# Who writes the two copies of the normalised q: one GpSimd instruction in place of one on VectorE and one on GpSimd

## The chip, the cores and the metric

The kernel runs on one core of one Trainium2 chip. The metric is the device time of one execution in microseconds (us), lower is better. Three runs of the kernel before gave 2298.14, 2298.34 and 2299.81 us.

## The reference

The layer is multi-query attention on a residual branch, with a bias made by a small MLP from relative positions. x is 16 batches of 512 rows of 512 numbers, there are 16 heads of 64, and one k and one v are shared by all heads.

```
xn = ln(x, g_norm)
q  = (xn @ Wq) split into 16 heads of 64
k, v = xn @ Wkv, with one null key and one null value ahead of them
q  = q / |q| * q_scale          # per row and head: the part that the change is about
k  = k / |k| * k_scale
sim  = 8 * q @ k^T + bias + causal and padding mask
out  = softmax(sim) @ v
x + ln(out @ Wout, g_out)
```

## The kernel before

**Tiles and steps.** A tile is 128 rows of x; a batch has four (j = 0 to 3), and there are 64. Tile j attends to (j + 1) x 128 keys, so widths grow from 128 to 512 and then fall back with the next batch. Each tile is cut into 16 steps h, one for each head. `run` (L202) walks all tiles and steps; batches 1 to 14 are a loop of the hardware whose body is one batch (four tiles, 64 steps).

**Pipeline.** Every engine walks the same steps, and the order of the work on each engine is the order in which the code issues it. In the tile's own steps the scores of head h are made (PE, L450 and L451), VectorE (DVE) adds the bias and takes the maximum (L751), and ScalarE (ACT) takes the exponential (L563). Eight steps later PE transposes that head's probabilities (L417), even heads are copied from PSUM by ACT (L504) and odd ones by DVE (L676), and at h = 0, 4, 8, 12 PE multiplies four heads by v (L432), which needs both copies. The 16 MATMULs or fewer of that product are one group here.

**Around the end of a tile.** At h = 15 DVE takes the statistics of the previous tile's output (L736 to L740) and makes z from them (L743), which frees the PSUM bank m1. At h = 1 of the next tile PE transposes the normalised x into m1 (L352), ACT takes the high half (L509), DVE at h = 2 the low half (xT_l, L236), and at h = 3 PE transposes the null probabilities (L360) and projects k and v.

**The normalised q.** PE makes q for the next tile at h = 5 to 9. ACT copies it to q_raw (L529) and squares it, DVE sums the squares (L680), and GpSimd (POOL) raises them to the power -1/2 (rnorm, L809). Then the four heads of group i are scaled by rnorm at step NORM_AT[i] = 10, 11, 14 and, in the next tile, 2. The product is wanted twice: PE transposes 128 columns at once (L392, at steps QT_AT[i] = 13, 15 and, in the next tile, 2 and 4), and both halves of the 128 rows that come out hold the same q, for the high and low part of k. So q_norm is [128, 8, 2, 64], a ring of eight heads with two copies each. DVE writes copy 0 (L716, semaphore q_norm_done) and POOL copy 1 (L828, semaphore q_norm_twice). Before it transposes a group PE waits for both, and ACT waits for both before it overwrites q_raw.

**What GpSimd does beside it.** At h = 0, 4, 8, 12 it waits for the reciprocal sums (rden, DVE L767), scales the null probabilities (L816) and then four heads of probabilities by rden in two instructions (L819) of 2 x 128(j + 1) elements in a row. All that is not told here stands in its queue in this order: at h = 2 L819 of h = 0 and then L828 of i = 3; at h = 10 and 11 L828 of i = 0, L809, L828 of i = 1, and then the null scores (L842, L844); at h = 14 L828 of i = 2, and at h = 15 o_rs (L852).

**Where DVE has L716 in its order.** In a step, after the low halves of L236, the copy L676 and the norms, and ahead of L736 and of L751. So the scores of the step always wait behind it.

Of the kernel before, what the change touches and what calls it, by code (L numbers as in the profile page):

```python
# [22 lines left out]
def cond_attention_kernel(nc, x, cond, mask, g_norm, wq, wkv, q_scale, k_scale, null_bias,  # L23
# [6 lines left out]
    P = 128  # L30
# [34 lines left out]
    with ctx:  # L65
# [3 lines left out]
        def sem(name):  # L69
            return ctx.enter_context(nc.semaphore(name))  # L70
# [61 lines left out]
        k_hl_lo, k_norm2c_done, k_rnorm_done = sem("k_hl_lo"), sem("k_norm2c_done"), sem("k_rnorm_done")  # L132
        q_norm_twice, oT_used = sem("q_norm_twice"), sem("oT_used")
        q_made, q_sq, norm2_done = ([sem(f"{n}{i}") for i in range(2)] for n in ("q_made", "q_sq", "norm2_done"))
# [44 lines left out]
        def need(eng, semaphore, value):  # L179

            if not isinstance(value, int) or value > 0:
                eng.wait_ge(semaphore, value)
# [112 lines left out]
        def _(pe):  # L295
# [47 lines left out]
            def piece(b, j, h):  # L343
# [38 lines left out]
                for i in range(4):  # L382
                    if h == QT_AT[i] and real(b, j, QT_TILE[i]):
                        V = tile_of(*where(b, j, QT_TILE[i]))
                        need(pe, q_norm_done, 4 * V + i + 1)
                        need(pe, q_norm_twice, 4 * V + i + 1)
                        if i == 0:
                            need(pe, k_hl_lo, V + 1)
                        else:
                            need(pe, qTl_ready, 4 * V + i)  # L390
                        for k in range(4):
                            last = nc.tensor.transpose(m0[:, k * P:(k + 1) * P], q_norm[:, (i * 4 + k) % 8].rearrange("p a d -> p (a d)"), ident[:])  # L392
                        last.then_inc(qT_made, 1)
# [63 lines left out]
        def _(act):  # L457
# [39 lines left out]
            def step(b, j, h):  # L497
# [26 lines left out]
                for half, bank in ((0, m1), (1, m0)):  # L524
                    if up and h == Q_DONE[half]:
                        need(act, q_made[half], U + 1)
                        need(act, q_norm_done, 4 * U - 2 + 2 * half)
                        need(act, q_norm_twice, 4 * U - 2 + 2 * half)
                        nc.scalar.activation(q_raw[:, half * HALF:(half + 1) * HALF], bank[:], ACT.Copy).then_inc(q_copied[half], 1)  # L529
# [44 lines left out]
        def _(dve):  # L574
# [76 lines left out]
            def step(b, j, h):  # L651
# [50 lines left out]
                if up and h == KT_AT + 1:  # L702
# [5 lines left out]
                    nc.vector.tensor_scalar(hm[DH:P, :], mask_u8[DH:P, uj * P:(uj + 1) * P], 1.0, -MASKED, ALU.subtract, ALU.mult).then_inc(kTl_ready, 1)  # L708
                for i in range(4):
                    if h == NORM_AT[i] and real(b, j, NORM_TILE[i]):  # L710
                        vb, vj = where(b, j, NORM_TILE[i])
                        V = tile_of(vb, vj)
                        need(dve, rnorm_done, 2 * V + i // 2 + 1)
                        need(dve, qT_made, 4 * V + i - 1)
                        slot = slice(4 * (i % 2), 4 * (i % 2) + 4)
                        nc.vector.tensor_tensor(q_norm[:, slot, 0, :], q_raw[:, 4 * i * DH:4 * (i + 1) * DH].rearrange("p (a d) -> p a d", d=DH),  # L716
                                                rnorm[:, vj % 2, 4 * i:4 * i + 4].unsqueeze(2).to_broadcast([P, 4, DH]), ALU.mult).then_inc(q_norm_done, 1)
                if real(b, j, 2):
# [62 lines left out]
        def _(pool):  # L781
# [20 lines left out]
            def step(b, j, h):  # L802
# [18 lines left out]
                for i in range(4):  # L821
                    if h == NORM_AT[i] and real(b, j, NORM_TILE[i]):
# [4 lines left out]
                        slot = slice(4 * (i % 2), 4 * (i % 2) + 4)  # L827
                        nc.gpsimd.tensor_tensor(q_norm[:, slot, 1, :], q_raw[:, 4 * i * DH:4 * (i + 1) * DH].rearrange("p (a d) -> p a d", d=DH),  # L828
                                                rnorm[:, vj % 2, 4 * i:4 * i + 4].unsqueeze(2).to_broadcast([P, 4, DH]), ALU.mult).then_inc(q_norm_twice, 1)
                if up and h == KV_AT + 2:  # L830
# [51 lines left out]
```

## Time and profile before

| | |
|---|---|
| median of three runs | 2298.34 us |
| span of the profiled execution | 2295.6 us, 2.7 below the median (its own time is not listed apart) |
| PE, DVE, ACT, POOL busy | 90%, 78%, 58%, 53% of the span |
| chain that ended last | PE 66%, issue 12%, DVE 11%, POOL 8% |
| one turn of the loop (a batch) | 136.0 us |

Busy time is an average over a batch whose tiles have different limits. The chain goes back from the last instruction to whatever released each one; "issue" in it is time in which an engine waited for nothing that the profile shows. Each turn of the loop repeats within 0.1 us, so one turn, from 1052.3 us on, can be read for all.

### The profile page before, as it was taken

What the parts mean: (1) busy time and instruction counts of PE and PEld (TensorE: products, weight loads), DVE (VectorE), ACT (ScalarE), POOL (GpSimd) and SP (SyncE); (2) the same over time, 40 slices, a digit from 0 to 9 for tenths busy, and PEclk for the clock granted to TensorE, in tenths of its full rate; (3) what the DMA queues carried; (4) which work ended last, traced back from release to release, by engine and by line L of the source; (5) the groups of instructions that cost most, each with busy time, mean ns of one, the idle gap of its engine ahead of it and who ended that gap; (6) DMA issues with size and microseconds to landing.
All of it is one profiled execution on the core that took longest, in us unless ns stands there. A gap on an engine that the chain in (4) does not pass through costs nothing.

```text
span 2295.6 us, 48570 instructions
## 1 busy us (share of the span) xinstructions
PE 2068.4 (90%) x12600; PEld 1575.9 (69%) x12600; DVE 1801.9 (78%) x5399; ACT 1341.5 (58%) x4101; POOL 1227.2 (53%) x1552
## 2 busy tenths in 40 slices
PE   4589999999999999899999989999998999999997
PEld 1367777767767777677767767776776767777775
DVE  6478887877878788787878878787887878878785
ACT  2166565656656666565656656565665656656564
POOL 0055565565555556555555646555555555655553
PEclk9799999999999999999999999999999999999999
DMA  4200000000000000000000000000000000000000
GB/s 130 89 1 21 20 11 22 20 12 20 21 12 20 22 20 12 20 21 12 20 15 17 21 21 11 22 20 13 20 21 12 20 22 20 12 20 21 11 15 15
DMA packets 28513, 49.82 MB, mean 22 GB/s; under 512 B 4369, under 2 KB 6929, under 8 KB 28193
## 3 DMA queue, kind: packets, MB, share of 16 engines
q1 hardware_dynamic: 28192, 46.07, 6.2%
q8 instruction: 138, 2.26, 0.4%
q14 instruction: 183, 1.49, 0.2%
HBM read 29.24 MB, written 16.82 MB: 20 GB/s over the span
## 4 chain that ended last, share of the span: by engine, by line
PE 66%; issue 12%; DVE 11%; POOL 8%; DMA 1%; ACT 1%; SPq 1%; DVEq 1%; POOLq 0%; ACTq 0%
PE bank L432 12%; PE bank L339 10%; PE bank L341 9%; PE bank L340 9%; PE bank L417 8%; PE bank L450 6%; POOL probs L819 5%; PE bank L451 5%; DVE probs L751 4%; PE bank L392 3%; POOL rnorm L809 2%; DVE xT_l L236 1%; DVE probs L676 1%; DVE q_norm L716 1%; DVE q_l L236 1%
## 5 line engine op out<-in xcount | busy, mean ns | idle before, releaser
L563 ACT ACTIVATE probs<-probs,neg_max 128x512 f32<-128x512 f32 (+3 forms) x1024 | 575.8, 562 | 620.4 <-DVE neg_max L751 607.1
L751 DVE CUSTOM_DVE_ANT_0 probs<-bank,bias,neg_null_s 128x512 f32<-128x512 f32 (+3 forms) x1024 | 557.8, 545 | 312.1 <-PE bank L451 197.4
L819 POOL TENSOR_TENSOR probs<-probs,rden 128x1024 f32<-128x1024 f32 (+3 forms) x512 | 647.8, 1287 | 0.0
L417 PE MATMUL bank<-ident,probs 128*128 128x128 f32 x2560 | 458.2, 277 | 59.5 <-issue 36.2
L816 POOL TENSOR_TENSOR null_p<-null_e,rden 128x12 f32<-128x12 f32 x256 | 53.9, 210 | 751.7 <-DVE rden L767 751.6
L417 PEld LDWEIGHTS bank<-ident,probs 128*128 128x128 f32 x2560 | 316.0, 141 | 131.3 <-issue 95.1
L432 PE MATMUL bank<-probs,v 128*64 128x256 f32 x2560 | 347.4, 402 | 28.4 <-issue 28.4
L504 ACT ACTIVATE probs<-bank 128x512 f32<-128x512 f32 (+3 forms) x512 | 217.4, 425 | 202.8 <-PE bank L432 195.1
L450 PE MATMUL bank<-k_hl,q_hh 128*128 128x256 f32 (+2 forms) x768 | 297.6, 388 | 0.0
L432 PEld LDWEIGHTS bank<-probs,v 128*64 128x64 f32 x2560 | 171.3, 141 | 155.8 <-issue 106.7
L809 POOL TENSOR_TENSOR rnorm<-norm2c,neg_half 128x8 f32<-128x8 f32 x128 | 219.4, 1714 | 77.8 <-DVE norm2c L684 77.8
L451 PE MATMUL bank<-k_hm,q_l 128*128 128x256 f32 (+2 forms) x768 | 259.8, 338 | 0.0
L676 DVE COPY probs<-bank 128x512 f32<-128x512 f32 (+3 forms) x512 | 245.1, 479 | 1.8 <-PE bank L417 1.7
L339 PE MATMUL bank<-wq_h,xT_h 128*128 128x512 f32 x512 | 224.5, 438 | 5.9 <-DVE null_pT L236 5.5
L339 PE MATMUL bank<-wo_h,oT_h 128*128 128x512 f32 x512 | 228.4, 446 | 0.0
L236 DVE TENSOR_TENSOR q_l<-bank,q_hh 64x512 fp32r<-64x512 f32 x256 | 173.9, 679 | 46.7 <-issue 41.9
L450 PEld LDWEIGHTS bank<-k_hl,q_hh 128*128 128x128 f32 x768 | 144.7, 188 | 88.5 <-issue 68.5
L340 PE MATMUL bank<-wq_l,xT_h 128*128 128x512 f32 x512 | 203.1, 397 | 0.0
L341 PE MATMUL bank<-wq_h,xT_l 128*128 128x512 f32 x512 | 203.1, 397 | 0.0
L341 PE MATMUL bank<-wo_h,oT_l 128*128 128x512 f32 x512 | 201.6, 394 | 0.0
L340 PE MATMUL bank<-wo_l,oT_h 128*128 128x512 f32 x512 | 201.2, 393 | 0.0
L563 ACT ACTIVATION_READ_ACCUMULATOR probs<-probs,neg_max 128x1 f32 x1024 | 191.9, 187 | 0.0
(135 smaller groups left out, 3885.2 us busy)
## 6 DMA issues: line engine op xcount, KB each, us to landing
x_in<-in_x SPq DMA_DIRECT2D x64, 256.0 KB, 2.8
out<-y SPq DMA_DIRECT2D x64, 256.0 KB, 2.7
probs<-bias_table SPq DMA_DIRECT2D x4, 1024.0 KB, 9.5
probs<-in_L_cond_Wq SPq DMA_DIRECT2D x1, 2048.0 KB, 13.2
probs<-in_L_cond_Wout SPq DMA_DIRECT2D x1, 2048.0 KB, 14.9
bias<-in_L_cond_w SPq DMA_DIRECT2D x1, 1024.0 KB, 9.0
mask_u<-in_mask_BxS_bf SPq DMA_DIRECT2D x16, 64.0 KB, 2.9
bias<-in_L_cond_b SPq DMA_DIRECT2D x2, 256.0 KB, 6.1
```

What stands on the lines that cost most here:

```text
L339: nc.tensor.matmul(dst, a_h, b_h, start=first, stop=False)
L340: nc.tensor.matmul(dst, a_h, b_l, start=False, stop=False)
L341: return nc.tensor.matmul(dst, a_l, b_h, start=False, stop=last)
L417: last = nc.tensor.transpose(pT_bank[hh % 2][:, k * P:(k + 1) * P], probs[:, hh, k * P:(k + 1) * P], ident[:])
L432: last = nc.tensor.matmul(o_bank[i * DH:(i + 1) * DH, 0:2 * P], v[:, k, :], probs[:, TR + i:TR + PR:2, k * P:(k + 1) * P], start=(k == 0), ...
L450: nc.tensor.matmul(bank[:, 0:n], q_hh[:, h, :], hl, start=True, stop=False)
L451: nc.tensor.matmul(bank[:, 0:n], q_l1[:, h, :], hm, start=False, stop=True).then_inc(scores_made, 1)
L563: nc.scalar.activation(probs[:, e, 0:n], probs[:, e, 0:n], ACT.Exp, bias=neg_max[:, ej % 2, e:e + 1], scale=-1.0, accum_out=sums[:, ej % 2 ...
L676: nc.vector.tensor_copy(probs[:, TR + hh % PR, 0:n], pT_bank[1][:, 0:n]).then_inc(pT_odd, 1)
L751: nc.vector.tensor_tensor_reduce(out=probs[:, h, 0:n], in0=score_bank[(j * H + h) % SR][:, 0:n], in1=bias[:, h, S - n:S], scale=-1.0, scal ...
L809: nc.gpsimd.tensor_tensor(rnorm[:, uj % 2, part], norm2c[:, uj % 2, part], neg_half[:, 0:8], ALU.pow).then_inc(rnorm_done, 1)
L819: nc.gpsimd.tensor_tensor(probs[:, lo:lo + 2, 0:n], probs[:, lo:lo + 2, 0:n], rden[:, qj % 2, lo:lo + 2].unsqueeze(2).to_broadcast([P, 2, ...
```

## The change

DVE's instruction is dropped. POOL's instruction writes [4 heads, 2 copies, 64], reading q_raw with a step of zero over the copies and rnorm with a step of zero over the copies and the 64 columns. The semaphore q_norm_twice goes, and with it one wait on PE and one on ACT.

```diff
@@ PE, ahead of the transposes of a group (L385) @@
                         need(pe, q_norm_done, 4 * V + i + 1)
-                        need(pe, q_norm_twice, 4 * V + i + 1)
@@ ACT, ahead of the copy to q_raw (L527) @@
                         need(act, q_norm_done, 4 * U - 2 + 2 * half)
-                        need(act, q_norm_twice, 4 * U - 2 + 2 * half)
@@ DVE (L709) @@
-                for i in range(4):
-                    if h == NORM_AT[i] and real(b, j, NORM_TILE[i]):
-                        vb, vj = where(b, j, NORM_TILE[i])
-                        V = tile_of(vb, vj)
-                        need(dve, rnorm_done, 2 * V + i // 2 + 1)
-                        need(dve, qT_made, 4 * V + i - 1)
-                        slot = slice(4 * (i % 2), 4 * (i % 2) + 4)
-                        nc.vector.tensor_tensor(q_norm[:, slot, 0, :], q_raw[:, 4 * i * DH:4 * (i + 1) * DH].rearrange("p (a d) -> p a d", d=DH),
-                                                rnorm[:, vj % 2, 4 * i:4 * i + 4].unsqueeze(2).to_broadcast([P, 4, DH]), ALU.mult).then_inc(q_norm_done, 1)
@@ POOL (L828) @@
-                        nc.gpsimd.tensor_tensor(q_norm[:, slot, 1, :], q_raw[:, 4 * i * DH:4 * (i + 1) * DH].rearrange("p (a d) -> p a d", d=DH),
-                                                rnorm[:, vj % 2, 4 * i:4 * i + 4].unsqueeze(2).to_broadcast([P, 4, DH]), ALU.mult).then_inc(q_norm_twice, 1)
+                        heads = q_raw[:, 4 * i * DH:4 * (i + 1) * DH].rearrange("p (a d) -> p a d", d=DH)
+                        nc.gpsimd.tensor_tensor(q_norm[:, slot, :, :], heads.unsqueeze(2).to_broadcast([P, 4, 2, DH]),
+                                                rnorm[:, vj % 2, 4 * i:4 * i + 4].unsqueeze(2).unsqueeze(3).to_broadcast([P, 4, 2, DH]),
+                                                ALU.mult).then_inc(q_norm_done, 1)
```

## Rows read from the trace of the kernel before

**Rows 1.** The page: busy time by engine, and the chain that ended last.

```profile
PE 2068.4 (90%) x12600; PEld 1575.9 (69%) x12600; DVE 1801.9 (78%) x5399; ACT 1341.5 (58%) x4101; POOL 1227.2 (53%) x1552
...
PE 66%; issue 12%; DVE 11%; POOL 8%; DMA 1%; ACT 1%; SPq 1%; DVEq 1%; POOLq 0%; ACTq 0%
```

**Rows 2.** One turn of the loop: stretch, its length, busy us by engine.

```profile
1188.30:1324.30 136.00, 126.16 (x782) 96.94 (x781) 109.35 (x333) 82.20 (x255) 76.44 (x97) 0.99 0.06 18
```

**Rows 3.** Groups of instructions by line: busy us, mean ns | idle before, releaser.

```profile
L751 DVE CUSTOM_DVE_ANT_0 probs<-bank,bias,neg_null_s 128x512 f32<-128x512 f32 (+3 forms) x1024 | 557.8, 545 | 312.1 <-PE bank L451 197.4 <-PE bank L417 94.0 <-issue 2.5
...
L716 DVE TENSOR_TENSOR q_norm<-q_raw,rnorm 128x256 f32<-128x256 f32 x256 | 178.7, 699 | 0.8
...
L828 POOL TENSOR_TENSOR q_norm<-q_raw,rnorm 128x256 f32<-128x256 f32 x256 | 180.0, 703 | 1.6 <-PE bank L392 1.5
...
L819 POOL TENSOR_TENSOR probs<-probs,rden 128x512 f32<-128x512 f32 x128 | 134.4, 1072 | 0.0
L819 POOL TENSOR_TENSOR probs<-probs,rden 128x256 f32<-128x256 f32 x128 | 75.9, 614 | 0.0
```

**Rows 4.** Tile q_norm, the instructions of L716: duration ns min/median/max, first and last start.

```profile
L716 DVE TENSOR_TENSOR q_norm<-q_raw,rnorm x256: 404/426/1569, 120.0 to 2241.7; 128x256 f32<-128x256 f32 x128
```

**Rows 5.** Timeline, tile 2 to 3: start, length, engine, idle before [releaser].

```profile
1152.32 1.52 PE L432 MATMUL bank<-probs,v 128*64 128x256 f32 x12 [0.99 <-issue]
...
1149.65 1.56 DVE L716 TENSOR_TENSOR q_norm<-q_raw,rnorm 128x256 f32<-128x256 f32 x1
1151.14 0.60 DVE L751 CUSTOM_DVE_ANT_0 probs<-bank,bias,neg_null_s 128x384 f32<-128x384 f32 x1
1151.67 0.54 DVE L676 COPY probs<-bank 128x384 f32<-128x384 f32 x1
...
1158.28 1.45 DVE L716 TENSOR_TENSOR q_norm<-q_raw,rnorm 128x256 f32<-128x256 f32 x1
1159.40 0.80 POOL L828 TENSOR_TENSOR q_norm<-q_raw,rnorm 128x256 f32<-128x256 f32 x1
1159.65 0.74 DVE L751 CUSTOM_DVE_ANT_0 probs<-bank,bias,neg_null_s 128x512 f32<-128x512 f32 x1
1161.14 0.63 PE L392 MATMUL bank<-ident,q_norm 128*128 128x128 f32 x4 [0.22 <-DVE q_l L236]
```

**Rows 6.** Timeline, end of tile 1.

```profile
1116.77 0.29 PE L451 MATMUL bank<-k_hm,q_l 128*128 128x256 f32 x1
1116.90 1.00 DVE L716 TENSOR_TENSOR q_norm<-q_raw,rnorm 128x256 f32<-128x256 f32 x1
...
1117.83 0.47 DVE L751 CUSTOM_DVE_ANT_0 probs<-bank,bias,neg_null_s 128x256 f32<-128x256 f32 x1
1118.74 0.62 PE L432 MATMUL bank<-probs,v 128*64 128x256 f32 x3 [0.54 <-issue]
```

**Rows 7.** Timeline, tile 0 to 1.

```profile
1088.02 0.28 PE L451 MATMUL bank<-k_first,q_l 128*128 128x128 f32 x1
...
1088.22 0.80 DVE L716 TENSOR_TENSOR q_norm<-q_raw,rnorm 128x256 f32<-128x256 f32 x1
...
1088.95 0.34 DVE L751 CUSTOM_DVE_ANT_0 probs<-bank,bias,neg_null_s 128x128 f32<-128x128 f32 x1
...
1091.50 0.63 PE L352 MATMUL bank<-ident,x_norm 128*128 128x128 f32 x4 [0.70 <-DVE y L743]
```

**Rows 8.** Timeline, start of tile 0 (after the turn of the loop).

```profile
1201.88 0.61 POOL L828 TENSOR_TENSOR q_norm<-q_raw,rnorm 128x256 f32<-128x256 f32 x1
...
1202.59 0.63 PE L392 MATMUL bank<-ident,q_norm 128*128 128x128 f32 x4 [0.71 <-issue]
```

**Rows 9.** Timeline, the steps 2 to 4 of tile 1 and of tile 2.

```profile
1096.91 0.48 DVE L751 CUSTOM_DVE_ANT_0 probs<-bank,bias,neg_null_s 128x256 f32<-128x256 f32 x1 [0.31 <-PE bank L417]
...
1124.75 0.80 POOL L828 TENSOR_TENSOR q_norm<-q_raw,rnorm 128x256 f32<-128x256 f32 x1
...
1126.46 0.60 PE L392 MATMUL bank<-ident,q_norm 128*128 128x128 f32 x4
```

More of the change, by code:

```diff
@@ L132, in cond_attention_kernel @@
         k_hl_lo, k_norm2c_done, k_rnorm_done = sem("k_hl_lo"), sem("k_norm2c_done"), sem("k_rnorm_done")
-        q_norm_twice, oT_used = sem("q_norm_twice"), sem("oT_used")
+        oT_used = sem("oT_used")
         q_made, q_sq, norm2_done = ([sem(f"{n}{i}") for i in range(2)] for n in ("q_made", "q_sq", "norm2_done"))
```

## The prediction

> **What bounds the kernel now.** I read the page first. PE is busy 90% and carries 66% of the chain that ended last; DVE is busy 78% and has 11% of the chain, POOL 53% and 8% [rows 1]. That says: mostly PE, but something else holds it now and then. A turn of the loop lasts 136.0 us, of which PE is busy 126 [rows 2]. Then I read the groups. DVE's main instruction L751 has 312 us of idle time ahead of it, nearly all ended by PE [rows 3], so through most of a tile DVE waits for PE, and time taken off it there is worth nothing. Last I went through one turn in the timeline and asked at each hole in PE which engine's work had just ended. In the middle of tiles there are none that DVE makes. They stand where one tile passes into the next: DVE has there, beside its steady work, the output's statistics, z, the low half of x and two of the four L716. PE waits for DVE's copies ahead of L432 (0.99 us in tile 2, 0.54 in tile 1) [rows 5, 6], for z ahead of L352 (0.70) [rows 7] and for the low half of q ahead of L392 (0.22) [rows 5]. So the question is where the sixteen L716 of a batch stand, and what POOL's longer instruction meets.
>
> **What is removed.** 256 L716 with 178.7 us of busy time, 699 ns each in the mean [rows 3], though the fastest takes 404 and the median 426 ns [rows 4]. Some are stretched. The one at 1158.28 lasts 1.45 us and ends at 1159.73, just after POOL's scaling of probabilities has ended (L828 starts behind it at 1159.40); the one at 1149.65 lasts 1.56 us [rows 5]. Both read two tiles in SBUF while POOL works. I therefore take each L716 at what it holds up, from its start to the start of the L751 behind it, and not at its width.
>
> The Trainium skill, SBUF — State Buffer, section "SBUF: two separate sides", says that a DVE instruction with two SBUF inputs and a GpSimd instruction that reads SBUF exclude one another for a whole instruction. The two long L716 look like that. By width alone (0.41 us each) the sum would be some 30 us smaller than mine below, and by the rule it is mine.
>
> Group by group, in one batch:
>
> - Groups i = 0 and 1 (steps 10 and 11, eight per batch): in the middle of a tile, where DVE comes to wait for PE anyway [rows 3]. Worth 0 to 0.4 us each; I take 0, since PE has no hole there.
> - Group 2 (step 14), tile 2: L716 starts at 1149.65 and L751 at 1151.14, so 1.49 us. The copy L676 that PE's L432 waits for stands right behind. PE itself is ready 0.99 us or a little more earlier; the rest is given back at the next holes, since z, the exponential of step 0, the high half of x on ACT and the low half on DVE follow in a chain that begins with L751, and PE's L360 waits for its end. Taken: 1.49.
> - Group 2, tile 1: L716 at 1116.90, L751 at 1117.83. The scores that this L751 reads come from L451, 1116.77 + 0.29 = 1117.06 [rows 6], so it can start at 1117.10. Taken: 0.73.
> - Group 2, tile 0: L716 at 1088.22, L751 at 1088.95; its scores are there at 1088.02 + 0.28 = 1088.30 [rows 7]. Taken: 0.65, of which PE has a hole of 0.70 ahead of L352 to give.
> - Group 2, tile 3: the turn of the loop follows at once, and holds all engines longer than this. Taken: 0.
> - Group 3 (step 2) in tile 3: 1158.28 to 1159.65, 1.37 us, but PE's hole behind it is small: 0.22 us by the row, and about 0.39 by the distance of the neighbouring MATMULs' starts (the matmuls' ends are modelled, and overlap). Taken: 0.39.
> - Group 3 in tiles 1 and 2: PE's L392 starts without a wait [rows 9], and in tile 1 DVE's L751 of step 3 waits for PE (0.31) [rows 9]. Taken: 0.
>
> Sum: 1.49 + 0.73 + 0.65 + 0.39 = 3.26 us per batch, x 16 = 52.2 us.
>
> **What is added.** POOL's L828 has the same q_raw, but writes and walks 512 elements in a row in place of 256. The trace has no such instruction. Below: as now, 0.61 us (if the second copy were free). Above: twice the 0.80 that it takes when DVE disturbs it [rows 5], 1.6 us. The nearest rows are L819's: 256 elements in 614 ns, 512 in 1072 [rows 3], and an undisturbed L828, whose runs are of 64, costs what L819 with 256 costs [rows 3, 8]. So I take 0.61 + 0.46 = 1.07 us, 0.46 more, 7.3 us more of POOL per batch: 76.4 becomes about 81 to 84 of 132, as the disturbances by DVE (mean 703 ns [rows 3] against 0.61 us alone [rows 8]) go.
>
> Who waits for it? Behind it in POOL's queue stand L809 and the null scores (step 11) and the copy of v (step 3); with POOL busy 53% [rows 1] its idle time ahead of the next L816 takes this up. Ahead of it the scaling L819 waits for DVE's rden, which moves forward with DVE. PE waits for it at L392. For groups 0 to 2 that comes three or four steps after it, and a step is 136.0 / 64 = 2.1 us. Group 3 has two steps:
> - tile 0: L828 ends at 1201.88 + 0.61 = 1202.49, and L392 starts at 1202.59, after 0.71 us of idle [rows 8]. POOL is last already. The whole 0.46 us is lost, in 15 of 16 batches (the first has no tile before): 6.9 us.
> - tile 3: L828 starts at 1159.40 and moves with DVE by 1.49 to 1157.91, ends at 1158.98; L392 moves by 1.49 + 0.39 from 1161.14 to 1159.26 [rows 5]. 0.28 us are left, 0.1 of them for the handing over. Nothing lost, but near.
> - tile 2: 1124.75 + 1.07 = 1125.82 against 1126.46 [rows 9]. Nothing lost. Tile 1 has a narrower scaling before it and more room.
>
> The waits taken from PE and ACT: these engines have had their semaphore already in nearly all cases; 0.
>
> **Sum.** 52.2 - 6.9 = 45.3 us. The profiled span of 2295.6 becomes 2250.3, and with the 2.7 us by which the median stands above the span, 2253. With 0.61 us for L828 nothing is lost in tile 0: 2246. With 1.6 us tile 0 loses 0.99 x 15 = 15 us and tile 3 0.35 x 16 = 6: 2267. Its own range: 2240 to 2267.
>
> **Rivals.**
> *Only the first hole closes.* Behind L432 ACT's queue, in order, or the POOL instruction that now lasts longer and keeps DVE's small instructions of step 15 waiting, becomes the last, and z and the low half of x come as late as now. Then only the idle ahead of L432 and L392 goes: 0.99 + 0.54 + 0.22 = 1.75 us (tile 0 next to nothing), x 16 = 28, less 6.9: 2277. For it: L716 itself shows that such stretching happens. Against it: ACT waits for DVE's L751 at these places, so it has room. 0.15.
>
> *DVE was worth more.* The L716 of the tile ends (half of them) hold 178.7 - 128 x 0.41 = 126 us if those in the middle are short ones; if PE can use half of what I left out (126 - 52 = 74, so 37) the time is 2216. For it: the turn of the loop and the groups taken at 0. Against: PE shows no hole there. Half-way, 2225, I still take in. 0.10.
>
> *PE bound, nothing shows.* If the holes are only the order in which PE sets its own work, the change is hidden: 2298. Against it two of the holes name DVE as what ended them [rows 5, 7]. 0.04.
>
> *Slower: q_norm comes too late at every tile's start.* One instruction on the slower engine in place of two side by side, and PE's L392 of step 4 waits for it. With a length d, tile 0 loses d - 0.61, tile 3 d - 1.25 and tile 2 d - 1.61; this eats the 3.26 us at d = 2.24 us, and at 2.9 us costs 2.0 us per batch, 32 us in all: 2330. For it: POOL is last in tile 0 already. Against: no plain multiply of POOL's costs over 2 us for 512 elements; it would need twice the time of L819. 0.06.
>
> The Trainium skill, GPSIMD Engine Reference, section "8. Key points", speaks against the change: "For elementwise work, the DVE is structurally ~2× faster." The fastest L716 against a POOL instruction of the same size is 404 ns [rows 4] to 0.61 us [rows 8], so 1.5 times here. By the rule's factor from 404 ns an estimate for 512 elements would be near 1.6 us, which is the upper end above, and not slower than before.
>
> **How the numbers follow.** Forecast 0.65, the rivals 0.15, 0.10, 0.04, 0.06. A measurement of this kernel tells about 0.2% (4.6 us) from no change. Faster is the forecast and the first two rivals, 0.90; same 0.04; slower 0.06. The range goes from 2225 to 2280: it holds the forecast's own range, the first rival and part of the second.
>
> **What would show it.** L716 gone, and DVE busy about 98 us per batch in place of 109. POOL's instruction near 1.07 us with 512 elements. A turn of the loop near 133.2 us. The holes ahead of L432 in tiles 1 and 2 gone or under 0.2 us. The hole ahead of L392 in tile 0 longer by 0.46, ended by POOL. In the middle of tiles DVE's idle time grows by what it no longer does. I am wrong if L828 takes over 1.6 us, if the holes ahead of L352 and L360 are as long or longer with ACT or POOL last, or if the turn of the loop stays over 135.

## The result, and the profile after

The changed kernel takes 2275.16 us (median of 4 runs, 2274.07 to 2278.43) against 2298.24 for the kernel before (4 runs, 2296.19 to 2299.81): a ratio of 0.9905, interval 0.9891 to 0.9919. It is 23 us faster. The forecast was 45 us (2253 us). The profiled execution took 2274.86 us, with a span of 2272.8. Two executions in a slower state (8326 us of fill256 below, 3322 us of the kernel before beside it) are left out of all ratios.

The page: busy time by engine, and the chain that ended last. It answers to [rows 1].

```profile
PE 2069.2 (91%) x12600; PEld 1578.0 (69%) x12600; DVE 1691.9 (74%) x5143; ACT 1335.0 (59%) x4101; POOL 1286.2 (57%) x1552
...
PE 68%; issue 11%; POOL 10%; DVE 9%; DMA 1%; SPq 1%; ACT 1%; DVEq 0%; POOLq 0%; ACTq 0%
```

DVE has 256 instructions and 110 us less, POOL 59 us more, and POOL has gained share in the chain while DVE has lost it. The groups by line, answering to [rows 3], with PE's projection of k, v and q (L339) and DVE's form of what was L751 (now L740):

```profile
L740 DVE CUSTOM_DVE_ANT_0 probs<-bank,bias,neg_null_s 128x512 f32<-128x512 f32 (+3 forms) x1024 | 560.4, 547 | 369.9 <-PE bank L450 212.5
...
L818 POOL TENSOR_TENSOR q_norm<-q_raw,rnorm 128x512 f32<-128x512 f32 x256 | 266.9, 1043 | 0.8 <-PE bank L391 0.7
...
L339 PE MATMUL bank<-wq_h,xT_h 128*128 128x512 f32 x512 | 224.3, 438 | 12.1 <-DVE null_pT L236 10.4
```

DVE's idle time ahead of the scores' instruction rose from 312 to 370 us: more than half of the 110 us that DVE no longer works turned into waiting for PE at this one line. POOL's instruction takes 1043 ns in the mean. The last row holds a wait that was not in my sum: 10.4 us in which PE waited for DVE's copy null_pT, against 5.5 us before. The duration of POOL's instruction hardly varies, by the rows of the tile q_norm (ns min/median/max), which answer to [rows 4]:

```profile
L818 POOL TENSOR_TENSOR q_norm<-q_raw,rnorm x256: 1036/1042/1050, 120.3 to 2221.7; 128x512 f32<-128x512 f32 x128
```

A stretch of 134 us in the loop, answering to [rows 2] (its turn is 134.45 us):

```profile
1040.00:1174.00 134.00, 125.59 (x780) 97.15 (x780) 102.48 (x316) 81.86 (x254) 80.11 (x96) 0.99 0.05 18
```

DVE is busy 102.5 us here, where about 98 were forecast. Part of the gap is a price of POOL's longer instruction. DVE's write of the mask for the new keys used to fall clear of POOL's multiply in three tiles of four. Now POOL's multiply lies across it in three of four, and it lasts longer (ns min/median/max, before and after; the same write in tile 0, into k_first, goes from a median of 224 to 1037 ns):

```profile
L708 DVE TENSOR_SCALAR k_hm<-mask_u x48: 223/224/469, 142.1 to 2228.4; 64x128 fp32r<-64x128 uint8 x48
L706 DVE TENSOR_SCALAR k_hm<-mask_u x48: 224/683/866, 142.9 to 2207.7; 64x128 fp32r<-64x128 uint8 x48
```

Together that is 1.8 us of DVE a batch. It falls in the middle of tiles, where no step of the table below shows a cost.

**Where the time came from.** I cut the turn at the start of each step's last scores MATMUL (L451 before, L450 after) and took each step's mean over batches 2 to 13. Of 64 steps, 52 differ by 0.02 us or less (together -0.04). The rest (us; "2, 15" is from step 15's cut on in tile 2, and so on):

```
tile, step               before   after    diff    forecast
0,15 + 1,0  (group 2)     3.12     2.75   -0.36    -0.65
1,15        (group 2)     2.33     1.80   -0.53    -0.73
2,15        (group 2)     3.44     2.43   -1.01    -1.49
3,3         (group 3)     3.29     2.87   -0.42    -0.39
1,4                       2.36     2.72   +0.36     0
2,4                       1.97     2.30   +0.34     0
3,15 + 0,0 to 0,3        15.93    16.03   +0.10    +0.46
turn                    136.01   134.45   -1.56    -2.80
```

Fourteen turns at 1.56 us are 21.8 us, and the two spans differ by 22.8. The turns aren't as alike as I wrote ahead of the prediction ("within 0.1 us"): those of the kernel before last from 134.7 to 137.1 us. The rows of group 2, of step 3,3 and of step 4 repeat to 0.03 us in batches 2 to 13, and step 0,3 to 0.05 us before and 0.13 after. All that varies by more than this lies from 3,15 to 0,2. From 3,15 to 0,3 single turns take 15.4 to 16.5 us before and 15.2 to 17.3 after. So the +0.10 of that row is within its scatter; its step 0,3 alone, where PE waits for POOL, grew from 4.04 to 4.26 us, +0.22.

Three things are off: group 2 brought 1.90 us where 2.87 were expected, 0.70 us were lost in two steps where nothing was expected, and tile 0 cost less than said (0.22 for 0.46).

**Group 2.** The timeline of the changed kernel, end of tile 2 (start, length, engine, idle before [releaser]); it answers to [rows 5]:

```profile
1141.32 0.68 DVE L236 TENSOR_TENSOR q_l<-bank,q_hh 64x512 fp32r<-64x512 f32 x1
...
1141.83 0.34 PE L450 MATMUL bank<-k_hm,q_l 128*128 128x384 f32 x1
...
1142.39 0.62 DVE L740 CUSTOM_DVE_ANT_0 probs<-bank,bias,neg_null_s 128x384 f32<-128x384 f32 x1 [0.40 <-PE bank L450]
```

DVE now stands idle for 0.40 us, since the scores it needs aren't there: L740 starts 0.56 us after their MATMUL started. Before, that MATMUL stood here:

```profile
1149.55 0.34 PE L451 MATMUL bank<-k_hm,q_l 128*128 128x384 f32 x1
```

So L751 could have begun at 1149.55 + 0.56 = 1150.11 and began at 1151.14 [rows 5]. What L716 cost was 1.03 us, and not the 1.49 between the two DVE starts. PE's hole of 0.99 us ahead of the product with v is gone:

```profile
1143.59 1.52 PE L431 MATMUL bank<-probs,v 128*64 128x256 f32 x12
```

By the means over batches 2 to 13, the holes at this place went from 0.99, 0.54 and 0.22 us (tiles 2, 1, 0) to nothing, and the one ahead of the transposes of q in tile 3 from 0.22 to nothing. The hole ahead of L352 between tiles 0 and 1 went only from 0.70 to 0.63.

**The loss at step 4.** The timeline of the changed kernel, tile 1, steps 3 to 4:

```profile
1089.53 0.16 DVE L747 TENSOR_TENSOR null_d<-neg_max,neg_null_s 128x4 f32<-128x4 f32 x1
...
1089.96 0.75 DVE L764 SCALAR_TENSOR_TENSOR y<-y,o_rs,x_in 128x512 f32<-128x512 f32 x1 [0.28 <-issue]
...
1090.75 0.28 DVE L236 TENSOR_TENSOR null_pT<-bank,null_pT 32x128 fp32r<-32x128 f32 x1
...
1091.18 0.47 PE L339 MATMUL bank<-wq_h,xT_h 128*128 128x512 f32 x1 [0.72 <-DVE null_pT L236]
```

The same place in the kernel before:

```profile
1097.44 0.16 DVE L758 TENSOR_TENSOR null_d<-neg_max,neg_null_s 128x4 f32<-128x4 f32 x1
1097.53 0.75 DVE L775 SCALAR_TENSOR_TENSOR y<-y,o_rs,x_in 128x512 f32<-128x512 f32 x1
...
1098.31 0.28 DVE L236 TENSOR_TENSOR null_pT<-bank,null_pT 32x128 fp32r<-32x128 f32 x1
...
1098.74 0.48 PE L339 MATMUL bank<-wq_h,xT_h 128*128 128x512 f32 x1 [0.37 <-DVE null_pT L236]
```

From the start of null_d to that of y it is 0.09 us before and 0.43 us after, with no releaser named ("issue"). Both losses stand in all 14 turns of the loop and not in the first and the last batch, whose instructions lie elsewhere in the program. null_pT and PE's L339 come late by as much: PE's wait is 0.72 in place of 0.37. In tile 2 it is the scores' instruction of step 3 that comes late in the same way, 0.91 us behind its MATMUL in place of 0.56:

```profile
1118.00 0.34 PE L450 MATMUL bank<-k_hm,q_l 128*128 128x384 f32 x1
...
1118.91 0.62 DVE L740 CUSTOM_DVE_ANT_0 probs<-bank,bias,neg_null_s 128x384 f32<-128x384 f32 x1 [0.76 <-PE bank L416]
```

**Tile 0.** The turn of the loop, answering to [rows 8]:

```profile
1054.19 3.75 POOL L808 TENSOR_TENSOR probs<-probs,rden 128x1024 f32<-128x1024 f32 x2
...
1057.90 1.04 POOL L818 TENSOR_TENSOR q_norm<-q_raw,rnorm 128x512 f32<-128x512 f32 x1
...
1058.30 0.65 DVE L747 TENSOR_TENSOR null_d<-neg_max,neg_null_s 128x4 f32<-128x4 f32 x1
...
1059.00 0.65 PE L391 MATMUL bank<-ident,q_norm 128*128 128x128 f32 x4 [0.90 <-POOL q_norm L818]
```

PE waits for POOL, as forecast, and starts 0.06 us after it ends (0.10 before). But the two scalings ahead of it are shorter than before, where L716 fell among them:

```profile
1197.99 3.93 POOL L819 TENSOR_TENSOR probs<-probs,rden 128x1024 f32<-128x1024 f32 x2
```

### The profile page after: what moved, and what is told of

Read it like the earlier page. It is cut to its first block, busy times and chain, and to the rows that moved or that the text cites. A ratio compares the mean times of both kernels' runs of the same rounds, so it can differ in the third digit from the quotient of the medians.

```text
span 2272.8 us, 47864 instructions
## 1 busy us (share of the span) xinstructions
PE 2069.2 (91%) x12600; PEld 1578.0 (69%) x12600; DVE 1691.9 (74%) x5143; ACT 1335.0 (59%) x4101; POOL 1286.2 (57%) x1552
## 3 DMA queue, kind: packets, MB, share of 16 engines
q8 instruction: 138, 2.26, 0.4%
q14 instruction: 168, 1.38, 0.2%
## 4 chain that ended last, share of the span: by engine, by line
PE 68%; issue 11%; POOL 10%; DVE 9%; DMA 1%; SPq 1%; ACT 1%; DVEq 0%; POOLq 0%; ACTq 0%
PE bank L431 12%; PE bank L339 10%; PE bank L341 10%; PE bank L340 10%; PE bank L416 8%; PE bank L449 6%; POOL probs L808 6%; PE bank L450 5%; PE bank L391 3%; DVE probs L740 3%; POOL rnorm L798 2%; DVE xT_l L236 1%; DVE probs L674 1%; POOL q_norm L818 1%; PE bank L329 1%
## 5 line engine op out<-in xcount | busy, mean ns | idle before, releaser
L740 DVE CUSTOM_DVE_ANT_0 probs<-bank,bias,neg_null_s 128x512 f32<-128x512 f32 (+3 forms) x1024 | 560.4, 547 | 369.9 <-PE bank L450 212.5
L808 POOL TENSOR_TENSOR probs<-probs,rden 128x1024 f32<-128x1024 f32 (+3 forms) x512 | 631.2, 1254 | 0.0
L818 POOL TENSOR_TENSOR q_norm<-q_raw,rnorm 128x512 f32<-128x512 f32 x256 | 266.9, 1043 | 0.8 <-PE bank L391 0.7
L450 PE MATMUL bank<-k_hm,q_l 128*128 128x256 f32 (+2 forms) x768 | 260.2, 339 | 0.0
L798 POOL TENSOR_TENSOR rnorm<-norm2c,neg_half 128x8 f32<-128x8 f32 x128 | 212.9, 1663 | 71.9 <-DVE norm2c L682 71.8
L339 PE MATMUL bank<-wq_h,xT_h 128*128 128x512 f32 x512 | 224.3, 438 | 12.1 <-DVE null_pT L236 10.4
L339 PE MATMUL bank<-wo_h,oT_h 128*128 128x512 f32 x512 | 228.4, 446 | 0.0
```

Source lines behind the costliest of these rows:

```text
L339: nc.tensor.matmul(dst, a_h, b_h, start=first, stop=False)
L450: nc.tensor.matmul(bank[:, 0:n], q_l1[:, h, :], hm, start=False, stop=True).then_inc(scores_made, 1)
L740: nc.vector.tensor_tensor_reduce(out=probs[:, h, 0:n], in0=score_bank[(j * H + h) % SR][:, 0:n], in1=bias[:, h, S - n:S], scale=-1.0, scal ...
L808: nc.gpsimd.tensor_tensor(probs[:, lo:lo + 2, 0:n], probs[:, lo:lo + 2, 0:n], rden[:, qj % 2, lo:lo + 2].unsqueeze(2).to_broadcast([P, 2, ...
L818: nc.gpsimd.tensor_tensor(q_norm[:, slot, :, :], heads.unsqueeze(2).to_broadcast([P, 4, 2, DH]), rnorm[:, vj % 2, 4 * i:4 * i + 4].unsquee ...
```

## The experiments

Five questions: what the loss at step 4 is; what POOL's length costs in tile 0; whether POOL's lateness costs elsewhere; which groups brought the gain; and why group 2 brought only 1.90 us. Step numbers below are cut as in the table above.

**The step 4 loss.** The two late instructions are entries 191 and 319 of DVE's program, counted in the loop's body as the trace records them, so 128 apart; the 256 instructions taken out have shifted all that follows. Theory A: every 128th entry the program stalls for some 0.35 us, and where that falls is an accident of the count. A run of small memsets at DVE's start, which the loop doesn't repeat, shifts all places and changes no work.

```diff
 # DVE's program, its first instructions
+            for i in range(64):
+                nc.vector.memset(k_squares[:, i % 64:i % 64 + 1], 0.0)
```

> The changed kernel, with 64 tiny memsets on VectorE ahead of everything, where it waits for its first transfers anyway. They only move VectorE's program by 64 instructions. Theory A (the two stalls of 0.35 us in steps 3 and 4 of tiles 1 and 2, which stand 128 entries of VectorE's program apart, belong to a place in the code): the stalls move to steps 10 to 12, where VectorE waits for PE, and PE's holes ahead of L339 go back to 0.54 and 0: 0.35 x 2 x 16 = 11 us less than the changed kernel, about 2264. Theory B (the stalls come from what GpSimd or the transfers do at that moment): same stalls at the same steps, 2275.

Measured 2262.32 us (2260.53 to 2265.71), ratio to the kernel before 0.9851 (0.9834 to 0.9867), as theory A had it. Steps 1,4 and 2,4 are back at 2.37 and 1.97 us. The timeline of this kernel, tile 1, steps 3 to 4 (lines stand two further down):

```profile
1084.66 0.16 DVE L749 TENSOR_TENSOR null_d<-neg_max,neg_null_s 128x4 f32<-128x4 f32 x1
...
1084.75 0.75 DVE L766 SCALAR_TENSOR_TENSOR y<-y,o_rs,x_in 128x512 f32<-128x512 f32 x1
...
1085.53 0.28 DVE L236 TENSOR_TENSOR null_pT<-bank,null_pT 32x128 fp32r<-32x128 f32 x1
...
1085.96 0.47 PE L339 MATMUL bank<-wq_h,xT_h 128*128 128x512 f32 x1 [0.37 <-DVE null_pT L236]
```

It is 0.09 us again, and PE's wait 0.37. The stall itself hasn't gone: it moved by 64 entries, to entry 255, in the middle of tile 1 (step 11). There the scores' instruction starts 0.85 us behind its MATMUL in place of the 0.50 that it takes in the changed kernel, and PE loses nothing by it.

```profile
1097.95 0.28 PE L450 MATMUL bank<-k_hm,q_l 128*128 128x256 f32 x1
...
1098.80 0.48 DVE L742 CUSTOM_DVE_ANT_0 probs<-bank,bias,neg_null_s 128x256 f32<-128x256 f32 x1 [0.78 <-PE bank L416]
```

The turn of the loop, from 3,15 to 0,3, is shorter too, by 0.56 us (15.47), which theory A didn't say; more on that below. The loop's turn is thus 133.2 us; over 14 turns that is 17.5 us, and the spans differ by 13.2. Of the remaining 4 us, 1.5 were lost in step 3 of the last tile and 1.2 behind the last scores; what holds them there is open.

```diff
+            for i in range(32):
+                nc.vector.memset(k_squares[:, i % 64:i % 64 + 1], 0.0)
```

> The same with 32 memsets. Theory A: the places of the stalls move to step 0 of tile 1, step 15 of tile 1, step 15 of tile 2 and step 3 of tile 0. Three of them stand in the stretch in which VectorE holds PE: the two holes ahead of L339 shrink, and others grow by up to 0.35 us each; up to 0.35 x 16 = 6 us slower than the changed kernel, 2275 to 2281. Theory B: no change, 2275.

Measured 2270.23 us (2268.51 to 2274.72), ratio 0.9888 (0.9872 to 0.9905). The losses at step 4 are gone, and one of 0.35 us is new in step 2,0, where z of tile 1 (now L734) is late at entry 287, which is 319 - 32:

```profile
1108.84 0.75 DVE L734 SCALAR_TENSOR_TENSOR y<-bank,o_mv,g_out_b 128x512 f32<-128x512 f32 x1 [0.31 <-issue]
```

So the place moved as said. Of the three places for which I expected a cost, only this one cost anything; why the other two don't is open. The time is lower than expected by that.

```diff
+            for i in range(1):
+                nc.vector.memset(k_squares[:, i % 64:i % 64 + 1], 0.0)
```

> The changed kernel with a single tiny memset on VectorE ahead of everything. Theory A, sharpened: the stall falls on whichever entry of VectorE's program begins a block of 128; one entry more makes these the waits just ahead of the STT for y (tile 1) and of the bias instruction (tile 2), which VectorE reads while it is busy or waiting for PE anyway. Then the two holes ahead of L339 shrink as with 64 memsets: near 2262. Rival A2: 64 memsets did it otherwise (they warm something up, or move the start): 2274 to 2275.

Measured 2263.84 us (2262.11 to 2265.60), ratio 0.9849 (0.9836 to 0.9863). One memset of 59 ns at the start of the program is worth 11 us, of which 0.69 us a turn are the two losses at step 4 and 0.2 us a turn come in at the turn of the loop, within its scatter. By the count the entry that stalls is now the one ahead of the late instruction, a wait, so the stall is covered by what is waited for.

```diff
 # the kernel before
+            for i in range(48):
+                nc.vector.memset(k_squares[:, i % 64:i % 64 + 1], 0.0)
```

> The kernel before with 48 memsets ahead, as a control for the runs that have them. By theory A its blocks of VectorE's program begin, with and without them, where VectorE waits or works through something else: no stall in a hole of PE. What is left is how the first instructions behind the turn of the loop come in, up to 0.3 us per turn: 2294 to 2302. If padding by itself made kernels faster: 2290 or less.

Measured 2300.03 us (11 runs, 2297.32 to 2302.14), ratio 1.0012 (1.0003 to 1.0021). Padding by itself brings nothing. In the kernel before, the same count puts the places at entries 27, 155, 283, 411 and 539, and with 48 memsets at 107, 235, 363 and 491; in neither does a step outside the turn of the loop pay for one (the largest change is 0.13 us, in step 10 of tile 0).

In pad32 and pad1 some of the places have one and some don't. The queues of the changed kernel from 1090.5 to 1090.8 us (packets, MB, share of 16 engines):

```profile
q14 instruction: 1, 0.01, 8.7%
```

And of the whole execution, where two queues carry instructions (2.26 MB in 138 packets are 16 KB each, 1.38 MB in 168 are 8 KB each):

```profile
q8 instruction: 138, 2.26, 0.4%
q14 instruction: 168, 1.38, 0.2%
```

The Trainium skill, Runtime: NRT & Kernel Launch, section "Instruction fetch mechanics", says that an engine's program streams in by itself in blocks of 16 KiB, 256 instructions, and that crossing a block is "mostly hidden". The packets of q8 agree with the 16 KiB. Those of q14, which go with VectorE's late instructions, are of 8 KB, the places are 128 entries apart, and one crossing in PE's path costs 0.35 us; there the measurement decides. That most crossings are hidden agrees: of the four places of a turn in the changed kernel, two cost PE something.

**What POOL's length costs in tile 0.** In the next kernel POOL writes 256 elements again and nobody writes copy 0 (it is set to zero once: half of q_norm is left out, so its time is that of DVE's saving alone).

```diff
+            nc.vector.memset(q_norm[:, :, 0, :], 0.0)
...
-                        nc.gpsimd.tensor_tensor(q_norm[:, slot, :, :], heads.unsqueeze(2).to_broadcast([P, 4, 2, DH]), ...
+                        nc.gpsimd.tensor_tensor(q_norm[:, slot, 1, :], heads, ...
```

> Only VectorE's relief: copy 0 of q_norm is not written at all (it stays zero), GpSimd writes copy 1 alone as before, 256 elements. Left out: half of q_norm. If GpSimd's longer instruction costs only what it holds up at the start of tile 0 (theory C): 0.43 x 15 = 6.5 us less than the changed kernel, 2268 to 2269, and a POOL instruction of 0.61 us. If it also keeps VectorE or PE elsewhere (theory D): 2255 or less.

Measured 2258.17 us (2255.99 to 2260.33), ratio 0.9832 (0.9816 to 0.9848). Lower than expected, and for a reason outside this question: the one memset shifts DVE's program by one entry, as in pad1, and the losses at step 4 are gone. The fair comparison is pad1's 2263.84: 5.7 us for POOL's 256 further elements, though the two intervals overlap. The step table is firmer and has it all in step 0,3: 3.85 us where the changed kernel has 4.26, so 0.41 us, x 15 = 6.2. That is theory C. The expected time had left out the stall.

The opposite test makes POOL late in the kernel before, by two small multiplies ahead of each L828:

```diff
+                        for a in range(2):
+                            need(pool, spare_done, 8 * V + 2 * i + a)
+                            nc.gpsimd.tensor_tensor(spare[:, a, :], neg_null_bias[:, 0:8], neg_null_bias[:, 0:8], ALU.mult).then_inc(spare_done, 1)
```

> Only GpSimd's price: the kernel before, with VectorE's L716 in place, and two small GpSimd multiplications (8 columns into spare tiles, about 0.2 us each) put ahead of each L828, so that its copy is ready some 0.45 to 0.6 us later. Theory C (only tile 0's group 3 is waited for): 0.45 to 0.6 x 15 = 7 to 9 us slower than before, about 2306. Theory D: 15 us slower or more, 2313 and up.

Measured 2313.89 us (2310.81 to 2316.84), ratio 1.0076 (1.0059 to 1.0093). The time is theory D's, but the places are theory C's: the step table changes in tile 0 alone (step 3: +1.10 us in the mean; the whole turn +0.98), and the other fifteen places where POOL comes late by as much cost nothing, as forecast. Tile 0 pays twice. Step 0,3 takes 4.96 us in eight of twelve turns, 0.92 more than before, 4.4 us in two, and 6.6 us in two, for which I have no cause. The timeline of tile 0:

```profile
1205.79 0.48 POOL L831 TENSOR_TENSOR spare<-neg_null_bias 128x8 f32<-128x8 f32 x2
...
1206.10 0.75 DVE L776 SCALAR_TENSOR_TENSOR y<-y,o_rs,x_in 128x512 f32<-128x512 f32 x1
1206.22 1.10 POOL L832 TENSOR_TENSOR q_norm<-q_raw,rnorm 128x256 f32<-128x256 f32 x1
```

The two small ones take 0.43 us up to the start of L832, and L832 takes 1.10 us in place of 0.61 [rows 8], since it now begins behind DVE's multiply for y, which reads two tiles of SBUF. In the changed kernel POOL began first there, and DVE's null_d was held: 0.65 us, where 0.16 is its length when nothing holds it. These rows and the long L716 of [rows 5] agree with the Trainium skill, SBUF — State Buffer, section "SBUF: two separate sides", by which such instructions of the two engines exclude one another and the one that starts first keeps the other out; the rows show it both ways round.

Can tile 0 be had back by leaving its group 3 as it was, on both engines?

```diff
 # pad64, and for i == 3 of tile 0 only:
+  DVE:  nc.vector.tensor_tensor(q_norm[:, slot, 0, :], ...).then_inc(q_norm_twice, 1)
+  POOL: nc.gpsimd.tensor_tensor(q_norm[:, slot, 1, :], ...).then_inc(q_norm_done, 1)
```

> 64 memsets as before, and in tile 0 alone group 3 is made as in the kernel before (VectorE copy 0, GpSimd copy 1). Theory C: tile 0's L391 gets its q_norm 0.43 us earlier in 15 batches: 6 us under the 2262 of the 64 memsets, 2256. Rival C2: VectorE's own instruction there, stretched by GpSimd's scaling, or the turn of the loop takes it back: 2260 or more.

Measured 2261.79 us (2261.50 to 2265.81), ratio 0.9845 (0.9831 to 0.9858): no different from pad64, so C2. Step 0,3 is 4.17 us in place of 4.26. DVE's instruction stretches POOL's scaling again (3.93 us for the pair, as before, against 3.75), which takes back 0.18 of the 0.43 us, and PE's transposes start 0.24 us after POOL has ended, where 0.06 was enough. That takes back another 0.18.

The rows of one turn:

```profile
1048.77 3.93 POOL L825 TENSOR_TENSOR probs<-probs,rden 128x1024 f32<-128x1024 f32 x2
...
1050.17 0.78 DVE L722 TENSOR_TENSOR q_norm<-q_raw,rnorm 128x256 f32<-128x256 f32 x1
...
1052.66 0.61 POOL L836 TENSOR_TENSOR q_norm<-q_raw,rnorm 128x256 f32<-128x256 f32 x1
...
1053.51 0.63 PE L394 MATMUL bank<-ident,q_norm 128*128 128x128 f32 x4 [0.85 <-POOL q_norm L836]
```

The order of PE's two waits goes with these 0.24 us. In this kernel PE waits first for POOL's semaphore, which comes last, and then for DVE's. So it is in g2_pad48 and g01_pad48 below, where PE starts 0.24 and 0.26 us after POOL's end. Where POOL's semaphore is the second wait (the kernel before, before_pad48, pool_late) it is 0.10 us, and where it is the only one, 0.06. That fits all thirteen traces, but no run changes the order alone. If it is the cause, this test charged tile 0 for something that the kernel before doesn't pay, and two writers there in the old order would be 0.14 us a turn better than measured here.

**Which groups brought it.** Each kernel here gives some groups to POOL alone and leaves the others as before. Both have 48 memsets, so that step 4 is free of the stall.

```diff
 # g2_pad48: two writers for i in (0, 1, 3), POOL alone for i == 2
 # g01_pad48: two writers for i in (2, 3), POOL alone for i in (0, 1)
+                    if h == NORM_AT[i] and real(b, j, NORM_TILE[i]) and (i in (0,1,3,)):
...
+                        nc.vector.tensor_tensor(q_norm[:, slot, 0, :], ...).then_inc(q_norm_twice, 1)
```

> Only group 2 (step 14) is made by GpSimd alone; groups 0, 1 and 3 as in the kernel before; 48 memsets keep the blocks of VectorE's program away from the ends of tiles. Theory E (what group 2 is worth is bounded by the moment at which PE has made the scores of step 14: 0.36, 0.53 and 1.01 us in tiles 0, 1 and 2, as the changed kernel's steps show, 1.90 us per batch): 30 us, 2268. Rival F (group 2 is worth the 2.87 us per batch of the forecast, and the other groups take some back): 46 us, 2252.

> Only groups 0 and 1 (steps 10 and 11) are made by GpSimd alone; 2 and 3 as before; 48 memsets. Theory of the forecast: in the middle of a tile VectorE waits for PE, so nothing changes: 2298. Rival: VectorE's relief of 3 us per batch there carries over to the end of the tile: 2285 or less.

Group 2 alone: 2266.49 us (2265.00 to 2268.24), ratio 0.9860 (0.9845 to 0.9875). Its steps are -0.35, -0.53 and -1.01, the values of the changed kernel, with groups 0, 1 and 3 as before (step 0,3 has +0.13, see the order of waits above). So group 2's sizes are its own, and nothing that the other groups did reduced them. Groups 0 and 1 alone: 2301.39 us (11 runs, 2296.44 to 2304.38), ratio 1.0014 (1.0005 to 1.0023), no gain where 2298 was expected: what DVE does in the middle of a tile is hidden. With before_pad48 at 1.0012 the two can't be told apart.

**Why group 2 brought 1.90.** Theory E: at step 14 DVE must wait for the scores, some 0.56 us from the start of their MATMUL, so up to some point time taken from it or given to it is free. Theory F: DVE sets the pace there, and what is added is lost. To pad64 I added an instruction of DVE at step 14, where L716 stood, with one tile read (a sum over the bias):

```diff
+                if h == 14 and up:
+                    need(dve, spare_done, U)
+                    nc.vector.tensor_reduce(spare[:], bias[:, 0, 0:256], AX.X, ALU.add).then_inc(spare_done, 1)
```

The other kernel has 0:512.

> The changed kernel with 64 memsets ahead, and in every step 14, where L716 of group 2 stood, VectorE sums 256 columns of a constant tile (about 0.4 us, one input in SBUF, so it does not meet GpSimd). Theory E (behind step 14's low half VectorE now waits for PE's scores, so that of the old L716's 0.73, 0.93 and 1.49 us only 0.36, 0.53 and 1.01 were worth anything): 0.37, 0.40 and 0.48 us are free there, and the sum costs 0 to 0.1 us per tile, 0 to 4 us in all, 2262 to 2267. Theory F (VectorE is the bound at step 14): 0.4 x 3 x 16 = 19 us, 2281.

> The same with 512 columns, about 0.68 us. Theory E: 0.31, 0.28 and 0.20 us per batch stick out, 0.79 x 16 = 13 us over the 2262 of the 64 memsets, 2275. Theory F: 0.68 x 3 x 16 = 33 us, 2295.

The tile spare shows what was added, 0.40 and 0.67 us; these two rows are from the two kernels in turn:

```profile
L712 DVE TENSOR_REDUCE spare<-bias x64: 399/400/404, 123.1 to 2196.4; 128x1 f32<-128x256 f32 x64
```

```profile
L712 DVE TENSOR_REDUCE spare<-bias x64: 666/669/671, 125.0 to 2210.5; 128x1 f32<-128x512 f32 x64
```

fill256: ratio 0.9863 (0.9845 to 0.9881), median 2265.02 us of three executions, against 2262.32 for pad64, whose interval overlaps. Its timeline at tile 2:

```profile
1134.51 0.34 PE L451 MATMUL bank<-k_hm,q_l 128*128 128x384 f32 x1
1134.60 0.40 DVE L712 TENSOR_REDUCE spare<-bias 128x1 f32<-128x256 f32 x1
...
1135.07 0.62 DVE L746 CUSTOM_DVE_ANT_0 probs<-bank,bias,neg_null_s 128x384 f32<-128x384 f32 x1
```

An instruction of 0.40 us at the place of the old one, and the scores' instruction starts 0.56 us after its MATMUL, as without it. Steps 1,15 and 2,15 change by 0.00, the end of tile 0 by 0.06. fill512: 2271.78 us (2270.26 to 2275.07), ratio 0.9889 (0.9874 to 0.9905). In tile 2:

```profile
1140.47 0.34 PE L451 MATMUL bank<-k_hm,q_l 128*128 128x384 f32 x1
1140.56 0.67 DVE L712 TENSOR_REDUCE spare<-bias 128x1 f32<-128x512 f32 x1
...
1141.15 0.60 DVE L746 CUSTOM_DVE_ANT_0 probs<-bank,bias,neg_null_s 128x384 f32<-128x384 f32 x1
```

0.68 us, so 0.12 over the 0.56, and step 2,15 grows by 0.10 us; tile 1 by 0.19, and tile 0 by 0.21 (0.27 from step 15 on, less 0.07 in step 14). The stretch from 3,15 to 0,3, behind the step 14 of tile 3, grows by 0.5, not far above its scatter. The whole turn grows by 1.07 us of 2.68 added. Theory E holds, and F, with 2281 and 2295, doesn't: the first 0.4 us in the tile's end are free. Of 0.67 us each tile's end lost 0.1 less than E had said (0.31, 0.28 and 0.20).

**The turn of the loop.** Steps 3,15 to 0,3 last 15.93 us before, 16.03 after, 15.47 in pad64, 15.71 in pad32, 15.46 in dve_only, as means of 12 turns. But single turns of one kernel differ by more than these means do (15.2 to 17.3 us in the changed kernel, 15.3 to 16.3 in pad64). Counted from PE's branch, DVE's rden of tile 3 starts after 9.05, 8.88, 8.22 and (pad1) 8.46 us in the median of 13 turns, and from 8.0 to 10.1 us in single turns of the changed kernel. I haven't found what sets this. An estimate from the scatter of the 12 turns: a mean is good to 0.1 or 0.2 us, so that the 0.56 us of pad64 may be real and the 0.10 of the changed kernel can't be told from nothing. A few us between two kernels can come from here alone, and pad64, pad1, split0_pad64 and fill256 differ by no more. None of these can be called the best; pad64 and pad1 (2262 and 2264) beat both kernels by a clear margin.

## Why the prediction was half right

*DVE's work at the tile's ends is what holds PE, and most of L716 elsewhere is worth nothing.* Right. Groups 0 and 1 brought nothing by themselves; the gain stands in the four places forecast, and in no other step.

*The hold of group 2, by the tile:* mis-sized, and the largest error. The step of the prediction that failed is "I therefore take each L716 at what it holds up, from its start to the start of the L751 behind it". In tile 2 I stopped there (1.49, measured 1.01). In tiles 0 and 1 I did ask when the scores arrive, but took the modelled end of the MATMUL plus 0.04 us, and the handing over takes longer than that. Where DVE waits for the scores, it starts 0.56 us after the start of the last MATMUL with 128 columns, 0.51 with 256 and 0.56 with 384. With that, tile 1 gives 1117.83 - (1116.77 + 0.51) = 0.55 (measured 0.53), tile 0 gives 1088.95 - (1088.02 + 0.56) = 0.37 (measured 0.36) [rows 6, 7], and tile 2 gives 1.03 (measured 1.01). The three sum to 1.95, measured 1.90, forecast 2.87: 0.97 too much in a batch, 15.5 us in 16. The right number could have been read in the trace of the kernel before, wherever DVE waits for PE. The L751 of [rows 9] starts at 1096.91, and its last MATMUL stands here, 0.50 us earlier:

```profile
1096.41 0.28 PE L451 MATMUL bank<-k_hm,q_l 128*128 128x256 f32 x1
```

In tile 2 the forecast also counted 0.5 us that PE would get back at later holes. It got nothing there: the steps behind 2,15 are unchanged, since DVE itself moved by 1.03 us only.

*Group 2 in tile 3, taken at 0:* right, but not because the turn of the loop holds everything. L716 fitted there into DVE's wait for the scores, and 0.16 us of that wait were left:

```profile
1187.87 0.40 PE L451 MATMUL bank<-k_hm,q_l 128*128 128x512 f32 x1
...
1187.93 0.40 DVE L716 TENSOR_TENSOR q_norm<-q_raw,rnorm 128x256 f32<-128x256 f32 x1
...
1188.49 0.75 DVE L751 CUSTOM_DVE_ANT_0 probs<-bank,bias,neg_null_s 128x512 f32<-128x512 f32 x1 [0.16 <-PE bank L451]
```

*Group 3 in tile 3, bounded by PE's own hole:* right, 0.42 for 0.39. Here I had taken the smaller of what DVE gives and what PE can use, which is the check that group 2 lacked.

*"The waits taken ... 0", "Groups 0 and 1 ... 0":* right for the instructions, but the step table needs a term for what taking out 256 instructions does to the rest of DVE's program. It moved a stall of 0.35 us into PE's path at two steps, in the 14 turns of the loop: 0.70 x 14 = 9.8 us. The forecast had this term at nothing. pad64 gives back 12.8 us and pad1 11.3, part of it from the turn of the loop. No row that I quoted could have told me; nothing in my list of rivals was of this kind either.

*POOL's instruction at 1.07 us:* right, 1.043. *Its price in tile 0, 0.46 a turn:* by POOL's own chain it was 0.43 more for q_norm and 0.18 less for the scalings ahead, which no longer share SBUF with L716, and 0.04 less for PE's start behind it, so 0.21 us. Step 0,3 measured +0.22; the whole stretch differs by +0.10, within its scatter. I had used the effect of L716 on POOL to price L716, and not looked for its other half. *Nothing lost in tiles 2 and 3:* right; POOL is done 0.31 us ahead of PE in tile 3 (forecast 0.28).

*DVE at 98 us a batch:* 102.5. I had taken off all of L716's 178.7 / 16 = 11.2 us, and busy time fell by 6.9 (109.35 - 102.48). Some of L716's time overlapped its neighbours' in the rows, and POOL's longer multiply now stretches the mask's write by 1.8 us a batch. I had asked what POOL's length does to PE and to POOL's own queue, and not what it does to DVE.

With the terms as measured, a turn of the loop gains 1.90 + 0.42, loses 0.70 and 0.10, and has 0.04 less in all other steps: 1.56 us, where 2.80 were forecast. Fourteen turns are 21.8 of the 22.8 us; the rest is in the first and the last batch, whose steps differ in their own ways. The direction was right, for the reason given.

The rival "only the first hole closes" (2277) came nearest in time. It was right that little comes back at later holes, and its 1.75 us a batch are close to the 1.97 that the holes ahead of L432 and L392 gave. Its cause isn't what happened: what comes last at step 14 now is PE's own scores, and neither ACT nor POOL. And it had neither the 9.8 us of the stall nor tile 0's smaller price, which happen to bring the sum near its time; that is luck.

## What to carry to other kernels

Price a removed instruction by the smaller of two numbers: from its start to the next instruction's, and from when that next one's other inputs can be there; read the second from a place where the engine really waits for that producer, with the same width, and not from a modelled end. When instructions are taken out of or put into an unrolled loop body, compare the gaps without a releaser on that engine before and after, and if one has come into the critical path, move it with a few idle instructions at the program's start. Look in the means of many turns before a stretch is said to have changed, and at how much single turns scatter. Work moved from VectorE to GpSimd is cheap where the consumer comes some steps later, and costs its whole extra length where GpSimd already ends the wait.

## What the runs showed of the hardware

- VectorE's program has a stall of about 0.35 us at places 128 entries apart; shown where it is not covered (entries 191 and 319) and by moving it with 1, 32 and 64 memsets. A memset of one column (59 ns, once) changed this kernel by 11 us, the turn of the loop included.
- From the start of the last scores MATMUL to the start of DVE's instruction that waits for it: 0.56 us with 128 or 384 columns, 0.51 with 256; the modelled ends stand at 0.28 and 0.34.
- GpSimd's multiply of q_raw by rnorm takes 1.043 us for 128 x 512 elements with both inputs broadcast, and 0.61 for 128 x 256 with rnorm broadcast. Beside a VectorE instruction with two SBUF inputs, 256 take up to 1.10, and VectorE's 128 x 4 subtraction goes from 0.16 to 0.65 us when GpSimd was first. VectorE's write of a 64 x 128 mask, with one SBUF input, goes from 0.22 to 1.04 us under GpSimd's multiply.
- PE started 0.06 us after GpSimd's last instruction where it had one wait, 0.10 where GpSimd's wait was the second of two, and 0.24 to 0.26 where it was the first; the order of waits was not changed by itself.
- The same instructions at the turn of the loop take 15.2 to 17.3 us in single turns of one kernel; the cause is open.
